# Selection of even heads moved from VectorE to GpSimd and ScalarE, and relative scores added in PSUM, in a two-layer vision tower

### Which function is being tuned?

```python
q, k, v = heads(x @ Wqkv.T + bqkv)                  # 16 heads, 256 tokens, 64 wide
scores = einsum('bhid,bhjd->bhij', q, k) * SCALE
rel_k = rel_k_emb[dist]                             # dist: clipped distance i - j, 129 values
scores = scores + einsum('bhid,ijd->bhij', q, rel_k)
threshold = top_k(scores, 64)[0][..., -1:]          # the 64th largest of each row of 256
scores = where(scores < threshold, -inf, scores)
attn = softmax(scores, axis=-1)
# attn is applied to v (and to rel_v by distance), and again to the result:
# three orders, mixed with sigmoid(alphas)
```

### What does the change do?

Heads 1, 3, 5, ... are selected as before. For even heads, VectorE stops after finding the threshold. GpSimd makes a penalty (-1e30 where the score is below the threshold, else 0) and adds it to the scores; ScalarE's exponential then gives 0 there, and it sums the row by its accumulator. The exponentials of an even head and of the odd head after it are both made in the odd head's slot, the even head's reciprocal, scaling, and trip through DRAM are one head later too, and the last even head of an image is finished in the next turn. The relative scores are no longer added by GpSimd: TensorE adds them into the scores' PSUM bank by a product with the identity, before ScalarE copies the bank out, so TensorE now waits for their DMA; their reads are issued ahead of the write of the probabilities.

```diff
         rel_out = [bsem(f"rel_written{i}") for i in range(2)]
         rel_back = [bsem(f"rel_read{i}") for i in range(2)]
         s1_ps = bsem("scores1_in_psum")
-        s1_left = bsem("scores1_left_psum")
         s1_ready = bsem("scores1_ready")
         max1_ready = bsem("rowmax1_ready")
         e1_ready = bsem("exp1_ready")
         p1_ready = bsem("probs1_ready")
         low_ready = bsem("low_clip_ready")
         nmax1_ready = bsem("rowmax1_negated")
+        limit_ready = bsem("limits1_found")
+        pen_ready = bsem("penalties1_ready")
+        cut_ready = bsem("scores1_cut")
         att_out = [bsem(f"att_written{i}") for i in range(2)]
         att_back = [bsem(f"att_read{i}") for i in range(2)]
         pT1_ps = bsem("probsT1_in_psum")
...
             def __init__(self, nxt, now, old):
                 self.j0, self.j1 = (1 if now is not None else PAIRS), (PAIRS if nxt is not None else PAIRS - 1)
                 self.g0, self.g1 = (-1 if old is not None else 0), (PAIRS - 2 if now is not None else -1)
-                self.x0, self.x1 = (-1 if old is not None else 0), (H1 - 2 if now is not None else -1)
+                self.x0, self.x1 = (-2 if old is not None else 0), (H1 - 3 if now is not None else -1)
                 self.m0 = -2 if old is not None else 0
+                self.s0 = -1 if old is not None else 0
 
             def makes(self, h):
 
...
 
             def spills(self, h):
 
-                return [h - 1] if self.x0 <= h - 1 <= self.x1 else []
+                return [x for x in ((-2, -1) if h == 0 else (h - 1,)) if self.x0 <= x <= self.x1]
 
             def pairs(self, h):
 
...
 
             def s(self, x):
 
-                return x - self.x0 + 1
+                return x - self.s0 + 1
 
             def m(self, g):
 
...
             rel_in = ssb("rel_in", [P, 2, NT, T])
             scores = ssb("scores", [P, SLOTS, NT, T])
             work = ssb("work", [P, NT, T])
+            pen = ssb("pen", [P, NT, T])
             top = ssb("top", [P, 2, NT, ROUNDS, 8])
             nmax1 = ssb("nmax1", [P, 2, NT])
             lowT = ssb("lowT", [P, 2, P + MAXREL])
...
                             .then_inc(rel_back[f % 2], 16)
 
                     def att_write(x):
-                        sp.wait_ge(scaled, n.s(x))
+                        if x >= n.s0:
+                            sp.wait_ge(scaled, n.s(x))
                         if x - 2 >= n.x0:
 
                             sp.wait_ge(att_back[x % 2], 16 * n.x_like(x - 2))
...
                     if old is not None:
                         sp.dma_start(end[:, :, :], rows(h_mid, old)).then_inc(load_end, 16)
                     for h in range(H1):
-                        for x in n.spills(h):
-                            att_write(x)
                         for j in n.makes(h):
                             if h % 2:
                                 rel_read(2 * j)
                                 rel_read(2 * j + 1)
+                        for x in n.spills(h):
+                            att_write(x)
                         for x in n.spills(h):
                             att_read(x)
                         for j in n.makes(h):
...
                         sp.wait_ge(end_saved, 32)
                     if now is not None:
 
-                        sp.wait_ge(att_back[(H1 - 2) % 2], 16 * n.x_like(H1 - 2))
+                        for x in (H1 - 4, H1 - 3):
+                            sp.wait_ge(att_back[x % 2], 16 * n.x_like(x))
 
                     sp.wait_ge(arrived, 4)
                     sp.sem_clear(range(body_sems[0], body_sems[-1] + 1))
...
                                 upper[:, 0:m].unsqueeze(1).to_broadcast([P, 2, m]), ALU.mult)
                         ins.then_inc(low_ready, 1)
 
-                    def rel_add(f):
-
-                        pool.wait_ge(s1_left, n.f(f))
-                        pool.wait_ge(rel_back[f % 2], 16 * n.j(f // 2))
-                        s = flat(scores[:, f % SLOTS])
-                        pool.tensor_tensor(s, s, flat(rel_in[:, f % 2]), ALU.add).then_inc(s1_ready, 1)
+                    def cut(h):
+
+                        pool.wait_ge(limit_ready, h // 2 + 1)
+                        if h:
+                            pool.wait_ge(cut_ready, h // 2)
+                        for t in range(NT):
+                            ins = pool.tensor_scalar(pen[:, t, :], scores[:, h % SLOTS, t, :],
+                                                     top[:, h % 2, t, ROUNDS - 1, 7:8], NEG, ALU.is_lt, ALU.mult)
+                        ins.then_inc(pen_ready, 1)
+                        pool.wait_ge(pen_ready, h // 2 + 1)
+                        s = flat(scores[:, h % SLOTS])
+                        pool.tensor_tensor(s, s, flat(pen), ALU.add).then_inc(cut_ready, 1)
 
                     def scale0(h):
                         for t, a, z in ((0, 0, P), (1, P, 3 * P)):
...
                                     pool.wait_ge(rs0_ready, (k - 1) // 2)
                                     scale0(k - 3)
                                     scale0(k - 2)
-                            if h % 2 and p == 4 * h + 2:
-                                for j in n.makes(h):
-                                    rel_add(2 * j)
-                                    rel_add(2 * j + 1)
+                            if h % 2 and p == 4 * h + 2 and now is not None:
+                                scale(h - 1)
                             if old is not None and p == ADD1:
                                 norm_end()
                             if old is not None and p == GATES:
                                 gates_scaled()
                         if now is not None and h + 1 < H1:
-                            scale(h)
+                            if h % 2:
+                                scale(h)
+                            else:
+                                cut(h)
                             negate(h + 1)
                         if h == 0 and now is not None:
                             if old is not None:
...
                     def front(j):
 
                         pe.wait_ge(rel_ready, n.f(2 * j + 1))
+                        for i in range(2):
+                            pe.wait_ge(rel_back[i], 16 * n.j(j))
                         for t in range(NT):
                             for i in range(2):
                                 at = slice(D1 * i, D1 * (i + 1))
-                                ins = pe.matmul(bank[1 + i][:, t * T:(t + 1) * T],
-                                                qkT1[at, j % 2, 0, t * P:(t + 1) * P],
-                                                qkT1[at, j % 2, 1, :], start=True, stop=True)
+                                pe.matmul(bank[1 + i][:, t * T:(t + 1) * T],
+                                          qkT1[at, j % 2, 0, t * P:(t + 1) * P],
+                                          qkT1[at, j % 2, 1, :], start=True, stop=False)
+                            for i in range(2):
+                                ins = pe.matmul(bank[1 + i][:, t * T:(t + 1) * T], ident[:, :], rel_in[:, i, t, :],
+                                                start=False, stop=True)
                         ins.then_inc(s1_ps, 1)
 
                     def qk1(j):
 
                         if j > n.j0:
-                            pe.wait_ge(s1_left, n.f(2 * j - 1))
+                            pe.wait_ge(s1_ready, n.f(2 * j - 1))
                         if j == 1:
                             pe.wait_ge(xnT_moved, 1)
                         src = xnT1
...
                         ins.then_inc(qk1_ps, 1)
 
                     def probs_over(x):
-                        if x >= n.x0:
+                        if x >= n.s0:
                             pe.wait_ge(scaled, n.s(x))
                         if x > 2 * n.g0:
 
...
 
                     def band_over(g):
                         for x in (2 * g, 2 * g + 1):
-                            if x >= n.x0:
-                                pe.wait_ge(att_back[x % 2], 16 * n.x_like(x))
-                            if x >= n.x0:
-                                pe.wait_ge(scaled, n.s(x))
+                            pe.wait_ge(att_back[x % 2], 16 * n.x_like(x))
                         if g > n.g0:
 
                             pe.wait_ge(avT_ready, ORDER * n.g(g - 1))
...
 
                     def scores_leave(f):
                         act.wait_ge(s1_ps, n.j(f // 2))
-                        if f >= SLOTS and now is not None:
-
-                            act.wait_ge(p1_ready, f - SLOTS + 1)
-                        leave(flat(scores[:, f % SLOTS]), bank[1 + f % 2][:, :], s1_left)
+                        if f >= SLOTS and now is not None and f % 2:
+
+                            act.wait_ge(p1_ready, (f - SLOTS) // 2 + 1)
+                        leave(flat(scores[:, f % SLOTS]), bank[1 + f % 2][:, :], s1_ready)
 
                     def qk_out(j):
```

(34 more changed lines are left out.)

### What does the profiler show before the change?

How to read it: one execution, slowest core, us unless ns; L and a number is a source line. 1 busy time by engine, 2 the same in 40 slices (tenths; PEclk the granted TensorE clock), 3 DMA queues, 4 the chain that set the end, 5 groups by cost and what they waited for, 6 DMA issues and landing times. The chain is left out here.

```text
span 3957.2 us, 65818 instructions
## 1 busy us (share of the span) xinstructions
PE 2931.4 (74%) x18040; PEld 1944.4 (49%) x18040; DVE 3506.5 (89%) x14527; ACT 1883.9 (48%) x5767; POOL 1619.1 (41%) x2758
## 2 busy tenths in 40 slices
PE   0367787878787878878787888787888878764465
PEld 0245555555555555555555555555555555542223
DVE  7519999999999999999999999999999999999112
ACT  0135555555645555555555555645555555543000
POOL 0123444444445454444444444445444444443101
PEclk9868988988897988888988888897888888887676
DMA  6002222222222222222222222222222222222599
GB/s 206 27 27 74 88 85 80 87 89 84 81 90 86 88 79 91 75 91 83 89 85 80 87 89 78 87 90 80 94 80 91 74 91 85 89 90 73 160 383 317
DMA packets 362023, 396.18 MB, mean 100 GB/s; under 512 B 88851, under 2 KB 350518, under 8 KB 359734
## 3 DMA queue, kind: packets, MB, share of 16 engines
q1 hardware_dynamic: 357046, 387.78, 30.3%
q10 hardware_dynamic: 4608, 4.20, 0.3%
HBM read 202.62 MB, written 189.27 MB: 99 GB/s over the span
## 5 line engine op out<-in xcount | busy, mean ns | idle before, releaser
L1550 DVE MAX8 top<-work 128x8 f32<-128x256 f32 x3584 | 1328.0, 412 | 0.0
L1558 DVE MATCH_REPLACE8 work<-top,work 128x256 f32<-128x256 f32 x3072 | 1232.3, 408 | 0.0
L835 POOL TENSOR_TENSOR scores<-scores,rel_in 128x512 f32<-128x512 f32 x256 | 325.5, 1293 | 563.2 <-ACT scores L1242 486.6
L848 POOL TENSOR_SCALAR probs<-probs,rsum 128x256 f32<-128x256 f32 x512 | 239.5, 480 | 582.1 <-DVE rsum L1576 550.5
L1377 ACT ACTIVATE probs<-scores,nmax 128x256 f32<-128x256 f32 x512 | 231.7, 501 | 376.6 <-POOL nmax L815 376.1
L1242 ACT ACTIVATE probsT<-bank 128x384 f32<-128x384 f32 (+1 forms) x512 | 277.1, 546 | 198.9 <-PE bank L962 118.4
L1172 PE MATMUL bank<-probsT,av 128*64 128x256 f32 x2048 | 289.9, 406 | 86.0 <-ACT av L1242 83.4
L840 POOL TENSOR_SCALAR probs<-probs,rsum 128x128 f32<-128x128 f32 (+1 forms) x512 | 222.0, 452 | 315.5 <-DVE rsum L1494 315.3
L1127 PE MATMUL bank<-xnT,wqk 128*128 128x256 f32 x1024 | 320.7, 469 | 30.5 <-ACT xnT L1242 30.5
L1568 DVE SCALAR_TENSOR_TENSOR probs<-scores,top,probs 128x256 f32<-128x256 f32 x512 | 286.5, 596 | 23.1 <-DVE top L1550 1.4
L1127 PEld LDWEIGHTS bank<-xnT,wqk 128*128 128x128 f32 x1024 | 235.8, 241 | 80.3 <-issue 35.7
(11 more groups left out here) (207 smaller groups left out, 6718.8 us busy)
## 6 DMA issues: line engine op xcount, KB each, us to landing
rel_scr<-rel_sb SPq DMA_DIRECT2D x256, 383.0 KB, 2.5
rel_in<-rel_scr SPq DMA_DIRECT2D x256, 256.0 KB, 3.2
att_scr<-probs SPq DMA_DIRECT2D x256, 256.0 KB, 2.2
w_all<-in_w SPq DMA_DIRECT2D x32, 1024.0 KB, 14.3
w<-in_w SPq DMA_DIRECT2D x32, 1024.0 KB, 12.7
band<-att_scr SPq DMA_DIRECT2D x256, 127.0 KB, 2.4
img<-in_x SPq DMA_DIRECT2D x4, 1024.0 KB, 5.0
h_tok<-img SPq DMA_DIRECT2D x4, 1024.0 KB, 3.9
```

The costliest lines, as they stand in the source:

```text
L835: pool.tensor_tensor(s, s, flat(rel_in[:, f % 2]), ALU.add).then_inc(s1_ready, 1)
L848: ins = pool.tensor_scalar(probs1[:, h % SLOTS, t, :], probs1[:, h % SLOTS, t, :], rsum1[:, h % 2, t:t + 1], 1.0, ALU.mult, ALU.mult)
L1550: last[t] = ch.step(dve.max(top[:, h % 2, t, r, :], src))
L1558: last[t] = ch.step(dve.match_replace(work[:, t, :], top[:, h % 2, t, r, :], src, NEG))
```

### How long did it take before?

| | |
|---|---|
| median of 3 runs | 3960.35 us (3957.94 to 3962.71) |
| the profiled execution, its time and its span | 3958.93 us, 3957.2 us |
| VectorE (DVE) busy | 3506.5 us, 89% of the span |
| TensorE (PE) busy | 2931.4 us, 74% |
| ScalarE (ACT) busy | 1883.9 us, 48% |
| GpSimd (POOL) busy | 1619.1 us, 41% |
| granted TensorE clock, mean of the span | 0.851 of full speed |

### Faster or slower?

New time over old: 1.0046, so close to no change.

The changed kernel took 3978.65 us (median of 4 runs, 3967.34 to 3981.42), the kernel before 3959.14 us beside it: a ratio of 1.0046, 95% interval 1.0029 to 1.0064. It is slower by half a per cent, with 173 us less work on VectorE. The profile of the changed kernel is that of its run of 3967.34 us.

What follows compares the result with a forecast made beforehand. VectorE, busy 984 of 1000 us in the second attention, was taken to set the pace: 3960 - 166 (select passes removed) + 60 (TensorE holding VectorE back) = about 3854 us, range 3790 to 3935 us.

Steps and rivals of the forecast that it cites:

- VectorE's saving: Half of VectorE's select pass goes: 49 us in the second attention's 1000 us stretch, 166 us in the kernel.
- what TensorE gives back: Where TensorE is dense, it holds VectorE back: 18 us in the 1000 us stretch, 60 us in the kernel.
- TensorE's waits were held to give way: In the second attention's stretch, 879 us of TensorE work fit in 951 us: 92%, where it had 81%.
- strongest way to the other side: TensorE stays within 86% busy, its waits on ScalarE and DMAs unchanged: kernel near 4035 us; chance of slower 0.09.
- The products' price: TensorE's 152 identity products in the second attention's stretch, at 472 ns each, take 72 us.
- GpSimd carries no net load: In the stretch, GpSimd loses 77 additions (98.1 us) and gets penalty passes for 38 heads, at most 99 us.
- ScalarE has slack: ScalarE's exponentials wait 100 us for the negated maximum in the stretch, so two heads' worth at once has room.

### Why was the prediction wrong?

An image's stretch of the kernel, from one barrier to the next, is called a turn below.

- **The forecast was 3854 us, 106 us faster; measured was 3979 us, 20 us slower.** The reasoning was: VectorE sets the pace, 166 us of its work go, and TensorE, made denser by the identity products, gives back 60.
- **VectorE's saving was right.** Its busy time fell by 173 us (3506.5 to 3333.4), by 166 as forecast and a little more, since the remaining select passes fell from 606 to 509 ns once GpSimd's additions of relative scores were gone.
- **The term that failed is what TensorE gives back: 60 us were forecast, about 190 came** (173 saved and 20 lost besides). VectorE's idle time rose from 0.85 to 14.5 us a turn of about 212 us. The main cause is the identity products on TensorE and its wait for their input: the changed kernel without the products took 3844 us, 134 us less (129 with each kernel set against the kernel before beside it), and VectorE's wait for scores was gone. With the products fed from a constant and no wait for the relative scores' DMA the kernel took 3927 us. So with the products in place that wait costs about 50 us, and the products by themselves at least about 82 us.
- **The wrong step behind the 60 us: TensorE's waits were held to give way.** The forecast let 879 us of TensorE's work fit into 951 us, 92% busy, which leaves 72 us for waits. The stretch had 190 us of them before, and the forecast counted 80, for the band and for ScalarE's yT copies. They went only to 164 us: 40 for yT and 30 for av (both are ScalarE's copies out of PSUM), 28.5 for the band (42 before), 14.5 new for the relative scores' DMA, and the rest in smaller ones. So TensorE reached 83% busy. For each turn it worked 171.7 us and waited 39.8 before, and worked 179.6 and waited 34.0 after; the forecast time is about 205.5 us a turn, which would have left 26 for waits. With every product issued twice it still waited 31.2. The forecast named this as its strongest way to the other side, at 86% and 4035 us, and gave it too small a chance. Why the waits stay, and which of ScalarE, the DMAs and the order of TensorE's list would have to change, was tried only for the one DMA.
- **The products' price was too low, but that did not make the miss.** They were priced at 152 x 472 ns = 72 us for 76 heads, but each fp32 product of this kernel has two records: the 152 products of the same shape were the 304 records with 96.0 us busy, and the added ones measured 97.1 us for 74 heads. At 72 us for 76 heads the forecast implied 243 us more work for TensorE in the kernel; its busy time rose by only 139, though the products took 338.8.
- **What softened it: the clock.** The granted TensorE clock in the stretch rose from 0.87 to 0.93 of the upper of its two levels (1.2 and 2.4 GHz) as TensorE had more to do, and the projections' matmuls fell from 96.0 to 77.6 us for the same 304 records. Over the whole kernel it was 0.86 without products, 0.90 with them and 0.91 with each issued twice. The Trainium skill's page "TensorE: Matmul & The Clock Gate", Part 1, says that the clock is set by how busy TensorE has been recently; the trace agrees in direction, 0.87 to 0.93.
- **The products alone, with VectorE's selection left whole, took 3995 us at 214.5 us a turn; the change took 214.0.** VectorE had 8.7 us less to do in a turn and the turn became 0.5 us shorter. So with the products in place VectorE's work hardly counts any more. Doubling the products made a turn 8.7 us longer, so TensorE's in-order list counts, with its waits for ScalarE's copies in it; how the pace is shared between the two was not separated.
- **"GpSimd carries no net load" was wrong, and cost little.** The two penalty passes of a head were held to be no longer than one addition; each took 1144 ns against 477 ns for a scaling pass of the same shape, so the pair outlasts the addition of 1271 ns by 80%, and GpSimd's busy time rose by 119 us. With this chain in place but no products, the kernel was still 110 us faster than before. Some 6.2 us of idle time a turn stayed on VectorE then, 4.5 of them where it waits for the feed-forward's second matmul.
- **"ScalarE has slack" held for the exponentials.** Its idle time before them fell from 100.7 to 50.8 us, and VectorE waited 8.2 us for them in the stretch. Without the products, with the exponentials bunched just the same, that wait was gone, so it came with TensorE's lateness and not from the bunching alone.
- **The selection moved alone would not have gained either.** With GpSimd adding the relative scores as before, the kernel took 3975 us: the additions now fell on VectorE's select passes and stretched those from 508 to 997 ns, 125 us in all. The 66 passes that met no addition took 496 ns. The Trainium skill's page "GPSIMD Engine Reference", section Specifications, says that GpSimd shares its SBUF interfaces with VectorE and contends with VectorE's instructions that have two SBUF inputs; the trace agrees, as the select pass (two inputs) doubled, and MAX8 (one input) took 413 ns under an addition and 412 without one.

So the late selection is held up either way. Relative scores cost 125 us by stretched select passes if GpSimd adds them in the late order, and some 130 us through TensorE if the products add them. Without any relative scores the kernel is 110 us faster than before, but not all of that is the late selection's: the kernel before also had select passes stretched by GpSimd's additions, and taking those additions away took about 49 us off VectorE's work. No run left the relative scores out of the kernel before.

### What carries over to other kernels?

Where one engine is 98% busy and a second one 81%, and both wait for each other in a fixed order, count what the second engine waits for before adding work to it: those waits (190 us in 1000 here) stayed for the most part (164), so it reached 83% busy, not 92%. Even with twice the products it reached 85%, in a slower kernel. Price an instruction by its group's busy time over the number of products in the program, and check that against the number of records. Added work on the second engine shows only in part, and the more the fuller that engine is (28% of its length showed here for the first set of products, 45% with the wait for its input, and 60% for the second set).

### What did the runs show of the hardware?

- A GpSimd tensor_scalar with a comparison (is_lt, then a multiplication) over 128x256 fp32 took 1144 ns; one with two multiplications, same shape, 477 ns.
- VectorE's scalar_tensor_tensor over 128x256, with two inputs in SBUF, took 496 to 509 ns on average in kernels where no GpSimd addition met it, 606 in the kernel before, and 997 where GpSimd's tensor_tensor additions mostly fell on it; the 190 passes that lay well under an addition took 1156 ns there. GpSimd's additions of 128x512 took 1360 ns over such a pass and 1271 otherwise. MAX8 took 412 to 413 ns either way.
- Four more identity products appended to a pair's burst lengthened it by 1.73 us, while the first four, alternating with the scores' products in each half, lengthened it by 2.32 us. Why the first set costs more was not tried.
